# Attention probabilities divided before they are weighed, outputs weighed in turned form, and the first rounding moved under an attention

## What was changed

In the transformers the scores' maximum is written negated, and the exponential reads the scores with it as its bias, four instructions of one head each in place of one; VectorE then sums the probabilities, takes the reciprocal and multiplies before they are turned. The weighing has the values as the stationary operand and gives outputs that are turned already, which ScalarE copies; the extra column of the values, the division behind the weighing and the turning of the outputs are gone. The floor and the power take q and k in one instruction of 16 columns. On TensorE the projection of v stands ahead of the first turning and the output mix between the two turnings. The rounding of layer 0's tokens and weights is done in steps between the maxima of its attention, and the weights are loaded ahead. In the norm that ends layer 3's attention, powers and statistics stand in another order.

```diff
-    VD = HD + 2
+    VD = HD
...
-        for kind, n in (("p0", now), ("p1", now), ("gate", ffn), ("up", ffn), ("q", turn), ("k", turn), ("o", now)):
+        for kind, n in (("p0", now), ("p1", now), ("gate", ffn), ("up", ffn), ("q", turn), ("k", turn)):
...
-                        for r in range(2):
-                            pool.wait_ge(floored.sem, floored.at(n, r + 1))
-                            pool.tensor_tensor(inv[:, n % 2, r, :], ssq[:, n % 2, r, :], g["half"][:, 0:8], ALU.pow).then_inc(inved.sem, 1)
+                        pool.wait_ge(floored.sem, floored.at(n))
+                        pool.tensor_tensor(inv[:, n % 2].rearrange("p r h -> p (r h)"), ssq[:, n % 2].rearrange("p r h -> p (r h)"), g["half"][:, 0:16],
+                                           ALU.pow).then_inc(inved.sem, 1)
...
-                        pe.wait_ge(o_in.sem, o_in.at(G - 1, 2))
+                        pe.wait_ge(o_in.sem, o_in.at(G - 1))
...
                 def turn_p(G, r):
-                    pe.wait_ge(exped.sem, exped.at(G, r + 1))
+                    pe.wait_ge(shared.sem, shared.at(G, r + 1))
                     bank = turn_bank(f"p{r}", G)
                     for j in range(4):
                         m = pe.transpose(bank[0:KEYS, j * P:(j + 1) * P], p[:, r, j, :], ident[:, :])
...
-                def weigh(G, r):
-                    if r == 0:
-                        pe.wait_ge(*v_ready(G))
-                    pe.wait_ge(T_in.sem, T_in.at(copied[f"p{r}", G]))
+                def weigh(G):
+
+                    pe.wait_ge(*v_ready(G))
+                    pe.wait_ge(T_in.sem, T_in.at(copied["p1", G]))
                     windows = (v0[:, G % 2], v1[:, G % 2] if window < HD else vn[:, G % RV])
                     for j in range(4):
                         for b in range(2):
-                            m = pe.matmul(S[64 * b:64 * b + 64, r, j * VD:(j + 1) * VD], pT[0:KEYS, r, j, 64 * b:64 * b + 64],
-                                          windows[b][0:KEYS, 2 * j + r, :], start=True, stop=True, skip_group_check=True)
+                            for r in range(2):
+                                m = pe.matmul(S[64 * r:64 * r + 64, 0, j * P + 64 * b:j * P + 64 * b + 64], windows[b][0:KEYS, 2 * j + r, :],
+                                              pT[0:KEYS, r, j, 64 * b:64 * b + 64], start=True, stop=True, skip_group_check=True)
                     m.then_inc(weighed.sem, 1)
-
-                def turn_o(G):
-                    pe.wait_ge(o_in.sem, o_in.at(G, 2))
-                    bank = turn_bank("o", G)
-                    for j in range(4):
-                        m = pe.transpose(bank[:, j * P:(j + 1) * P], o[:, j, :, :].rearrange("p r d -> p (r d)"), ident[:, :])
-                    m.then_inc(T_up.sem, 1)
...
-                    pe.wait_ge(T_in.sem, T_in.at(copied["o", t * NG + NG - 1]))
+                    pe.wait_ge(o_in.sem, o_in.at(t * NG + NG - 1))
...
                     if ahead is not None:
                         project("k", ahead)
+                        project("v", ahead)
                     if now is not None:
                         turn_p(now, 0)
-                    if ahead is not None:
-                        project("v", ahead)
+                    if tail is not None:
+                        mix_heads(tail)
                     if now is not None:
                         turn_p(now, 1)
-                    if tail is not None:
-                        mix_heads(tail)
                     if ffn is not None:
                         gate_up(ffn)
                     if turn is not None and ffn is None:
                         turn_qk("q", turn)
                     if now is not None:
-                        weigh(now, 0)
-                        weigh(now, 1)
+                        weigh(now)
...
                         turn_qk("k", turn)
-                    if now is not None:
-                        turn_o(now)
                     if ffn is not None:
                         down(ffn)
...
                 def exponentials(G, r):
-                    act.wait_ge(subbed.sem, subbed.at(G, r + 1))
-                    act.activation(p[:, r].rearrange("p h k -> p (h k)"), p[:, r].rearrange("p h k -> p (h k)"), ACT.Exp).then_inc(exped.sem, 1)
+                    act.wait_ge(maxed.sem, maxed.at(G, r + 1))
+                    for j in range(4):
+                        m = act.activation(p[:, r, j, :], S[:, r, j * KEYS:(j + 1) * KEYS], ACT.Exp, bias=nmax[:, r, j:j + 1])
+                    m.then_inc(exped.sem, 1)
...
+                def copy_o(G):
+                    act.wait_ge(weighed.sem, weighed.at(G))
+                    act.activation(oT[:, G % NG].rearrange("p j k -> p (j k)"), S[:, 0, :], ACT.Copy).then_inc(o_in.sem, 1)
...
                     if ahead is not None and ffn is None:
                         copy_v(ahead)
+                    if now is not None and ffn is not None:
+                        copy_o(now)
+                    if turn is not None:
+                        act.activation(qT[:, turn % 2].rearrange("p j k -> p (j k)"), turned("q", turn), ACT.Copy).then_inc(T_in.sem, 1)
+                    if now is not None and ffn is None:
+                        copy_o(now)
                     if turn is not None:
                         t, gi = divmod(turn, NG)
-                        act.activation(qT[:, turn % 2].rearrange("p j k -> p (j k)"), turned("q", turn), ACT.Copy).then_inc(T_in.sem, 1)
                         src = turned("k", turn).rearrange("p (j k) -> p j k", j=4)
...
-                    v.wait_ge(summed.sem, summed.at(n, r + 1))
-                    v.tensor_scalar(ssq[:, n % 2, r, :], ssq[:, n % 2, r, :], 1e-24, None, ALU.max).then_inc(floored.sem, 1)
+                    if r:
+                        both = ssq[:, n % 2].rearrange("p r h -> p (r h)")
+                        v.wait_ge(summed.sem, summed.at(n, 2))
+                        v.tensor_scalar(both, both, 1e-24, None, ALU.max).then_inc(floored.sem, 1)
 
                 def normalise(kind, n):
                     r = 0 if kind == "q" else 1
...
                     v.tensor_tensor(qn[:, r], wa[:, wa_job[kind, n] % 3, :].rearrange("p (h d) -> p h d", h=8),
                                     spread(inv[:, n % 2, r, :], 2, HD), ALU.mult).then_inc(normed.sem, 1)
+
+                def share(G, r):
+                    v.wait_ge(exped.sem, exped.at(G, r + 1))
+                    v.tensor_reduce(den[:, r, :], p[:, r], X, ALU.add).then_inc(added.sem, 1)
+                    v.wait_ge(added.sem, added.at(G, r + 1))
+                    v.reciprocal(rden[:, r, :], den[:, r, :]).then_inc(recip.sem, 1)
+                    v.wait_ge(recip.sem, recip.at(G, r + 1))
...
                             v.wait_ge(scored.sem, scored.at(now, r + 1))
-                            v.tensor_reduce(nmax[:, r, :], scores, X, ALU.max).then_inc(maxed.sem, 1)
-                            v.wait_ge(maxed.sem, maxed.at(now, r + 1))
-                            v.tensor_tensor(p[:, r], scores, spread(nmax[:, r, :], 2, KEYS), ALU.subtract).then_inc(subbed.sem, 1)
+                            v.tensor_reduce(nmax[:, r, :], scores, X, ALU.max, negate=True).then_inc(maxed.sem, 1)
+                        share(now, 0)
                     if ahead is not None:
                         if ahead % SLOTS == 0:
                             make_tables(layer_of(tile_of(ahead)))
                         sums("q", ahead)
+                    if now is not None:
+                        share(now, 1)
                     if turn is not None:
                         for r in range(2):
...
-                    if now is not None:
-                        for r in range(2):
-                            out = S[:, r, 0:4 * VD].rearrange("p (h d) -> p h d", h=4)
-                            v.wait_ge(weighed.sem, weighed.at(now, r + 1))
-                            v.reciprocal(rden[:, r, :], out[:, :, HD]).then_inc(recip.sem, 1)
-                            v.wait_ge(recip.sem, recip.at(now, r + 1))
-                            v.tensor_tensor(o[:, :, r, :], out[:, :, 0:HD], spread(rden[:, r, :], 2, HD), ALU.mult).then_inc(o_in.sem, 1)
                     if tail is not None:
...
+                    def round_step(i):
+
+                        k, step = divmod(i, ROUND_STEPS)
+                        if k >= len(parts):
+                            return
+                        size = widths[k]
+                        src, a = parts[k]
+                        c, sc, inv = constants[:, 0:size], scale[:, k, 0:size // BL], inverse[:, 0:size // BL]
+                        if i:
+                            v.wait_ge(r_stepped, i)
+                        if step == 0:
+                            v.tensor_reduce(sc, blocks(src), X, ALU.max, apply_absolute_value=True).then_inc(r_stepped, 1)
+                        elif step == 1:
```

(167 more changed lines are left out.)

38 lines of the change are left out of this document (18 added, 20 removed).

## The computation

```python
# layer 2: 6 layers, 16 heads of 64, window 32; layer 3: 2 layers, 8 heads, window 64
q, k, v = split(shift_tokens(x) @ Wqkv)
q, k = rotary(l2norm(q) * qs), rotary(l2norm(k) * ks)
sim = einsum('bhwie,bhwje->bhwij', q, look(k)) * 8.0
attn = softmax(where(mask, -max, sim))
out = einsum('bhwij,bhwje->bhwie', attn, look(v))
x = out @ Wo + x
x = (a * gelu(gate)) @ W2 + b2 + x      # a, gate from layer_norm(shift_tokens(x)) @ W1 + b1

# layer 0, feed-forward, every operand of its three products:
scale = maximum(max(abs(xb)) / 6, 1e-12)     # xb: blocks of 16
xq = nearest_of_grid(xb / scale) * scale
```

## Baseline

| | |
|---|---|
| median of 3 runs | 4119.81 us (4113.49 to 4121.21) |
| profiled execution, its span | 4123.83 us, 4122.1 us |
| granted TensorE clock, mean | 0.963 |
| busy share of PE, DVE, ACT, POOL | 90%, 70%, 59%, 56% |

### Its profile

How to read it: one execution, slowest core, us unless ns; L and a number is a source line. 1 busy time by engine, 2 the same in 40 slices (tenths; PEclk the granted TensorE clock), 3 DMA queues, 4 the chain that set the end, 5 groups by cost and what they waited for, 6 DMA issues and landing times. The chain is left out here.

```text
span 4122.1 us, 101183 instructions
## 1 busy us (share of the span) xinstructions
PE 3719.1 (90%) x40355; PEld 2527.8 (61%) x40365; DVE 2877.2 (70%) x6487; ACT 2448.5 (59%) x4999; POOL 2308.0 (56%) x2225
## 2 busy tenths in 40 slices
PE   7976999998999979999999999999999998768886
PEld 5554555544666646666666666666666666646665
DVE  3347454412666658888888888888888887558885
ACT  2223555523455557777767776777777776447775
POOL 1004000001111268888888888888888886257773
PEclk9997999998999989999999999999999999889998
DMA  0000000000000021112112112112111111120110
GB/s 20 2 8 23 1 1 1 6 24 7 2 2 2 2 79 41 41 41 67 41 41 67 41 41 67 41 41 67 41 41 38 41 41 33 34 69 23 24 24 19
DMA packets 103248, 128.53 MB, mean 31 GB/s; under 512 B 38232, under 2 KB 55680, under 8 KB 101888
## 3 DMA queue, kind: packets, MB, share of 16 engines
q1 hardware_dynamic: 102784, 122.05, 11.0%
HBM read 31.95 MB, written 3.54 MB: 9 GB/s over the span
## 5 line engine op out<-in xcount | busy, mean ns | idle before, releaser
L404 POOL TENSOR_TENSOR t_inv<-t_ssq,half 128x8 f32<-128x8 f32 x448 | 779.8, 1743 | 82.7 <-DVE t_ssq L682 62.5
L455 PE MATMUL t_wa<-t_w_qkv,t_resid 128*128 128x512 f32 x1344 | 694.4, 616 | 45.4 <-DMA t_scales<-in_L_ffn_k_scale 41.4
L415 POOL TENSOR_TENSOR t_ra<-t_qn,t_rot 128x512 f32<-128x512 f32 x448 | 570.3, 1273 | 85.1 <-DVE t_qn L689 76.7
L606 ACT ACTIVATE t_p<-t_p 128x384 f32<-128x384 f32 (+1 forms) x448 | 241.8, 540 | 331.2 <-DVE t_p L706 322.4
L715 DVE TENSOR_TENSOR t_ra<-t_ra,t_rb 128x512 f32<-128x512 f32 x448 | 311.0, 716 | 123.0 <-POOL t_rb L417 123.0
L484 PEld LDWEIGHTS t_T<-ident,t_p 128*96 128x96 f32 (+1 forms) x1792 | 193.1, 129 | 313.8 <-ACT t_p L606 280.4
L416 POOL TENSOR_TENSOR t_rb<-t_qn,t_rot 128x256 f32<-128x256 f32 x448 | 367.3, 820 | 0.0
L417 POOL TENSOR_TENSOR t_rb<-t_qn,t_rot 128x256 f32<-128x256 f32 x448 | 335.4, 749 | 0.0
L680 DVE TENSOR_REDUCE t_ssq<-t_sq 128x8 f32<-128x512 f32 x448 | 304.9, 681 | 12.0 <-ACT t_sq L598 8.2
L455 PEld LDWEIGHTS t_wa<-t_w_qkv,t_resid 128*128 128x128 f32 x1344 | 212.5, 192 | 163.2 <-issue 133.1
L492 PE MATMUL t_T<-ident,t_ra 128*128 128x128 f32 x1792 | 267.6, 277 | 44.0 <-ACT t_gg L645 32.4
(11 more groups left out here) (408 smaller groups left out, 8381.8 us busy)
## 6 DMA issues: line engine op xcount, KB each, us to landing
t_v<-t_vn SPq DMA_DIRECT2D x192, 198.0 KB, 2.6
t_v<-t_vn SPq DMA_DIRECT2D x248, 132.0 KB, 2.4
t_v<-t_vn SPq DMA_DIRECT2D x144, 66.0 KB, 1.9
t_w_qkv<-in_L_ffn_Wqkv SPq DMA_DIRECT2D x6, 1536.0 KB, 6.7
t_v<-t_nothing SPq DMA_DIRECT2D x48, 66.0 KB, 1.9
t_w_o<-in_L_ffn_Wo SPq DMA_DIRECT2D x6, 512.0 KB
f_h<-t_L_ffn_h_w SPq DMA_DIRECT2D x2, 1024.0 KB, 8.2
t_w<-in_L_ffn_W SPq DMA_DIRECT2D x6, 341.0 KB
```

The source lines that it names most:

```text
L404: pool.tensor_tensor(inv[:, n % 2, r, :], ssq[:, n % 2, r, :], g["half"][:, 0:8], ALU.pow).then_inc(inved.sem, 1)
L415: pool.tensor_tensor(ra[:, n % 2, r], qn[:, r], spread(cos, 1, 8), ALU.mult).then_inc(cosd.sem, 1)
L455: pe.matmul(bank, resid[:, b, lo:lo + P], w_qkv[:, l % 2, at:at + 512], start=True, stop=True).then_inc(wa_up.sem, 1)
```

## Measured

The edit cost 9.2% of the run time.

The changed kernel takes 4502.17 us, median of 4 runs (4489.95 to 4502.6), against 4120.51 us before (4113.49 to 4121.21): a ratio of 1.0923, interval 1.0904 to 1.0942. The profiled execution has a span of 4500.9 us and a mean granted TensorE clock of 0.954.

The account below looks back on a forecast made before the run. An almost closed ring of VectorE and GpSimd was taken to bound a transformer tile, with waits entering it. 4120 + 355 (first transformer) + 48 (second) - 18 (layer 0's rounding) = 4505 us, range 4350 to 4610.

Parts of the forecast that it names:

- the predicted ring: Transformers: almost closed ring of VectorE and GpSimd bounds a tile; waits entering it make 24.5 us a tile, 3.7 more.
- The chain of one group on VectorE and GpSimd: One group's steps from first maximum: exponentials, divisions of probabilities, sums, one power, normalising q and k, ending at 11.7 us.
- A tile, 24.5 us predicted: First transformer: two groups, the residual (0.7) and the layer norm (0.4) make 24.5 us, 3.7 more; 355 over 96 tiles.
- only now can the one power start: GpSimd's merged power waits for k sums and floor at 7.3 us; sixteen columns take 3.1, ending at 10.4.
- The way in which it was to end faster: Cheaper power (1.4 us a group less), sum and multiplication at half time (1.1 less): about 4070 us; faster 0.10.
- the first half: Faster case, GpSimd: the power on sixteen columns costs no more than on eight, 1.4 us a group less.
- Layer 3: Second transformer: its 32 groups lose about 1.5 us each, 48 in all.
- The rounding of layer 0, moved under the attention: Layer 0's feed-forward: 27.7 us of VectorE rounding moves under the attention before it; some 18 us stay as gain.

## Looking back

### Why the time came out as predicted, and where the reason fell short

The main cause of the loss is that the probabilities are divided before they are turned (transposed on TensorE): with the division left out the changed kernel took 4244.92 us instead of 4502.17, and with q's and k's powers taken apart again as well 4033.97 instead of 4486.36. The division puts waits for the exponentials and two sums and multiplications into VectorE's queue ahead of all that comes after, and it makes TensorE's turning, and the feed-forward behind it, late. Measured with two powers: done in full, but into a tile that nothing reads, so that the turning need not wait, the division cost 228.9 us over none; the wait of the turning added 223.5. The merged power, one instruction of 16 columns for q and k, is a second cause that mostly hides behind the first: 15.8 us with the division in place, 210.9 without it, 152 alone in the kernel before (4272.75 against 4120.88).

A ring, below, is a chain of waits that leads from one group's first maximum round to the next group's.

- **The time, 4505 us predicted, 4502.17 measured, slower by 9.2%.** Near, in part because errors cancelled: the transformer of layer 2 lost 324 us in 95 tiles where 355 was forecast for 96, that of layer 3 59 where 48 was, layer 0's part gained 22.4 where 18 was, and some 17 us more were not in the sum. These lie in the filling of the two transformers: from the first projection to the first layer-norm statistics layer 2 took 55.0 us instead of 43.9 and layer 3 44.0 instead of 35.1, while the stretch between the two transformers became 3 us shorter. There is luck in the range too: with the two powers apart, where the predicted ring no longer ends last, the time (4486.36) still lies in it.
- **The chain of one group on VectorE and GpSimd.** Predicted from the first maximum: exponentials at 1.66 us, sums of k floored at 7.3, power done at 10.4, q and k normalised at 11.7. The trace has, from 2007.23 us, 1.65, 7.38, 10.38 and 11.70. One term in it was too small: the multiplication of the probabilities was taken at 0.56 us and took 0.71 on average. The power of 16 columns was put at 3.1 us from the 1 and 8 columns' times and took 2.90.
- **A tile, 24.5 us predicted, 23.88 measured (12.37 and 11.51 for its two groups), 24.13 on average over the stage.** The second group was shorter, its sums of k being floored 6.97 us after the maximum.
- **The step that failed: "only now can the one power start", taken as what closes the ring.** It does end last in layer 2, but a second ring of nearly the same length lies behind it: division, turning, gate, activation, hidden values, down projection, then residual (VectorE) and scores (TensorE), next maximum. With two powers again, for which the predicted ring alone led to 4330 us, the kernel took 4486.36. The prediction saw the division only as delay to the sums, not as delay to the turning.
- **The way in which it was to end faster.** It asked for a power that costs no more on 16 columns than on 8, and for a sum and a multiplication from SBUF at half their time. Neither came: the power took 2.90 us against 1.73, the sum 0.54 and the multiplication 0.71. With q's power free to start early the loss stayed, so the first half alone could not have done it.
- **Layer 3.** Forecast as the same ring, at 1.5 us a group for which no row was given; there the power does not end last. VectorE waits 0.69 us for the gate and 0.45 for TensorE ahead of the layer norm, and normalising follows with no wait; a tile of 12.72 us became 14.27 (medians), with the turning's wait. So 1.5 came near by luck. With the division written aside and two powers it was 13.26, with no division 12.51.
- **The rounding of layer 0, moved under the attention.** Right in kind: the first product of hidden values starts at 301.06 us instead of 324.06, and the end of the layer moves by 22.4 us.

What stays open: the division aside together with the merged power was not run, so the 228.9 and 223.5 us are known for two powers only; and TensorE's clock was lower in the kernel with two powers and the division (0.96 from 2000 to 2500 us) than in the others of these sums (0.99 or 1.00), by an estimated 28 us that are part of the 223.5, with its cause not shown.

### What to carry to other kernels

When work is moved from the end of a chain to its middle, its duration is not the price: ask for every engine that waits behind the new place, and follow each of those chains round to the start of the next pass. Two rings of nearly equal length hide each other, so that undoing one cause shows almost nothing (15.8 us here) though it costs 210.9 where the other is gone; only all four combinations show how much each costs with and without the other. Merging two small instructions into one saves the engine's time (two powers of 1.73 us became one of 2.90) and can still lose, when the first of the two was running in a gap that the second has to wait out.

### What the runs showed of the hardware that was not expected

VectorE's multiplication of the probabilities, both inputs in SBUF, took 0.56 us with GpSimd idle and 1.07 us while GpSimd worked on its rotary products, of which the one that overlapped it took 1.04 us in place of about 0.72. The subtraction before the change, which reads the scores, took 0.56 us on average. The Trainium skill, "GPSIMD Engine Reference", Specifications, says that VectorE and GpSimd contend for their shared SBUF interface in instructions with two SBUF inputs; this trace agrees, with 1.07 against 0.56 us.

TensorE's granted clock differed between the kernels. From 2000 to 2500 us it was 1.00 in the kernel before, 0.99 in the changed one, 0.96 with the two powers apart and 0.93 with the sums of k ahead of the rotary additions, though TensorE waited about as long for the division in the second of these as in the third (69.2 and 68.4 us). Within one kernel it changed from tile to tile: from 1782.1 to 1807.9 us of the changed kernel it was 0.87 and the tile took some 25.8 us, in the tile before 1.00 and 23.9. Windows of the changed kernel (us, busy time of PE, PEld, DVE, ACT, POOL, granted clock, DMA share, GB/s):

```profile
1758.20:1782.10 23.90, 18.69 (x217) 13.10 (x216) 18.14 (x42) 16.63 (x42) 17.45 (x16) 1.00 0.14 35
1782.10:1807.90 25.80, 21.07 (x217) 15.61 (x216) 18.15 (x42) 16.77 (x42) 17.11 (x16) 0.87 0.13 32
```

The same 12 matmuls of the gate and up took 2.76 us there and 1.78 us elsewhere: part of that time at the lower of the clock's two levels, 1.2 GHz, in place of 2.4. TensorE had stood 1.39 and 1.22 us before the two turnings ahead of them, as it did in tiles that kept the full clock, so these waits alone do not say when the clock falls. Over the whole change this is small: the mean tile of layer 2 lies 0.26 us above the median one, some 25 us over 95 tiles, the slower tiles at the start of each layer among it.
